# Query projections started eight steps earlier, the last two moved among the narrow attention units, and those units cut to the keys their queries can see

## The chip, the cores and the metric

The kernel runs as one program on the 8 cores of one Trainium2 chip. Each core has five engines that run side by side and meet only at semaphores: PE (TensorE, matrix products into PSUM), DVE (VectorE), ACT (ScalarE), POOL (GpSimd) and SP (SyncE, which here only issues DMAs); POOL issues DMAs too, those that turn f32 in HBM into bf16 on the way. The metric is device microseconds (us) of the slowest core, for one execution. Cores share no work during the run; each has 1,024 of the 8,192 query rows.

## What is computed

The reference is a pre-norm layer. `x` is (2, 4096, 2048).

```
x = x + Attention(layernorm(x))
x = x + FFN(layernorm(x))

Attention:  q_sem, q_geo: 16 heads x 32 each;  k_sem, k_geo: 4 heads x 32;  v: 4 heads x 64
            rope on q_geo and k_geo
            keys and values of positions 0..3071 are averaged in blocks of 64 -> 48 pooled keys
            the last 1,024 positions stay as they are                          -> 1,024 local keys
            softmax((q_sem.k_sem + q_geo.k_geo)/sqrt(32), key position <= query position) @ v @ Wo
FFN:        logits = x @ gate_w (8 experts);  scale = sum of the top two logits
            y = relu(x @ up_w)^2 @ down_w + (x @ expert_weight) * scale
            layernorm(y) * gamma + beta
```

## The kernel before

Each core reads all 4,096 rows of its batch element as 32 tiles of 128 rows, since every row feeds keys, and owns every fourth tile (8 own tiles) for queries. Its work runs in stages.

**Front.** A loop over steps `s`. At step s DVE takes the mean and variance of tile s (`moments`, L865 and L867), ACT makes the reciprocal deviation (`rstd`, L1102 and L1104), and DVE or ACT writes the normalized tile in bf16 (L871 or L1149). PE works two steps behind, on tile s-2: `token_groups` multiplies the tile by pooling weights (16 products of 66 columns, L603, for the 24 remote tiles) and turns own and local tiles by products with the identity (16 of 128 columns, L609); ACT copies each PSUM group out (L1157, L1164). Among these groups stand the projections (`project`, 16 products of 512 columns, L616): two for each own tile (its query halves, at `QFIRST[t]` and the step after) and one for each of the 8 local tiles (keys and values, at `KVSTEP[t]`). DVE scales a query half out of PSUM (L939), POOL applies rope to it (L433 to L438), PE turns the result (L686, the list `b7`) and ACT stores it (L1190). `PLACE` says which step loads which tile. Five buffers (`NX = 5`) hold tiles of x: SP loads tile t when tile t-5 has been normalized. POOL issues the eight DMAs of the query weights wq, each after the norm of one more tile, and then the four of wkv. On PE and ACT the order is one fixed list each; an instruction that waits holds all behind it.

**Pooled products** (`PPSTEP`, L655 to L666): keys and values of the pooled blocks from the pooled x, then a rope of the pooled keys on DVE (L955 to L967).

**Narrow units.** Own tiles 0 to 5 see pooled keys only (48, and one mean over everything for rows that see none: `NKEY` = 49 columns for each of 16 heads). Six units, one a tile: PE scores (L710), DVE mask, row maximum and subtraction (L981, L986, L988), ACT exp (L1206), DVE sum, reciprocal and scaling (L995, L997, L999), PE turning (L724), ACT copies (L1213), PE values (L738), ACT copies (L1218).

**Wide units.** Own tiles 6 and 7 with local keys, in 32 units of one head each (PE L760 to L763, L580, L793), and beside them the output projection of the other tiles (`output_projection`, L537), which needs the weights wo (L474, issued on POOL after the last query projection).

**FFN.** Expert product (L591), up (L832) and down products (L852) and the last norm.

## Time and profile before

| | |
|---|---|
| median of 3 runs | 1456.04 us (1453.87 to 1456.76) |
| the profiled execution's own time | 1457.86 us |
| its span, slowest core (core 2) | 1456.3 us |
| spans of the 8 cores | 1446.5 to 1456.3 us |
| PE busy | 1303.6 us, 90% of the span |
| DVE, ACT, POOL busy | 524.4, 333.1, 230.2 us |

The front, the pooled products and the narrow units take the first 274 us of the span; the wide units follow until about 431, and the FFN fills the rest. A row of a timeline gives the start, the busy time, the engine, the line, the operation and, in brackets, how long the engine had been idle before and what ended that. Times are from the start of the span.

### The profile page before, as it was taken

How to read it: one execution, taken by the hardware profiler on the slowest of the kernel's cores; microseconds unless marked ns; L12 is line 12 of the kernel's file. 1: busy time of each engine (PE TensorE's matmuls, PEld its weight loads, DVE VectorE, ACT ScalarE, POOL GpSimd, SP SyncE). 2: the span in 40 equal slices, each digit the busy share in tenths (PEclk: the TensorE clock that was granted, in tenths of full speed). 3: DMA queues.
4: the chain of work that ended last, by engine and by line, in shares of the span. 5: the costliest groups of instructions: out<-in, count | busy, mean ns of one | idle time of the engine just before them, and what ended most of it. 6: DMA issues, size and time to landing. Idle time of an engine off the chain costs nothing.

```text
span 1456.3 us, 19499 instructions; the slowest of 8 cores (1446.5 to 1456.3 us)
## 1 busy us (share of the span) xinstructions
PE 1303.6 (90%) x7209; PEld 619.0 (43%) x7209; DVE 524.4 (36%) x831; ACT 333.1 (23%) x622; POOL 230.2 (16%) x190
## 2 busy tenths in 40 slices
PE   2259884689989989999999999999999999999997
PEld 1125443344554434444444444444444444444443
DVE  6548636688960000131142132142032032011445
ACT  4447752544642111100100100100100100111211
POOL 1114231044423000000000000000000000000573
PEclk9999996698989999999999999999999999999999
DMA  9999509566639947706705805804803912942234
GB/s 235 264 214 246 170 10 212 76 149 164 167 81 162 166 55 109 123 0 96 136 1 86 142 5 75 143 15 65 152 16 54 155 24 42 161 72 97 99 122 174
DMA packets 73772, 165.15 MB, mean 113 GB/s; under 512 B 34512, under 2 KB 45392, under 8 KB 65360
## 3 DMA queue, kind: packets, MB, share of 16 engines
q0 software_dynamic: 31696, 86.72, 37.6%
q1 hardware_dynamic: 41984, 77.18, 18.2%
q8 instruction: 60, 0.98, 0.3%
q14 instruction: 32, 0.26, 0.1%
HBM read 226.49 MB, written 16.78 MB: 167 GB/s over the span
## 4 chain that ended last, share of the span: by engine, by line
PE 75%; DMA 12%; DVE 5%; issue 4%; ACT 2%; DVEq 0%; POOL 0%; ACTq 0%; SPq 0%; POOLq 0%
PE PSA L852 30%; PE PSA L832 25%; PE PSA L591 6%; PE PSA L616 6%; DMA arena<-wu 6%; PE PSA L537 3%; DMA arena<-xb 3%; DMA arena<-we 2%; DMA arena<-wq 2%; PE PSA L580 1%; DVE arena L1023 1%; PE PSA L609 1%; PE PSA L666 1%; DVE arena L1009 1%; PE PSA L793 1%
## 5 line engine op out<-in xcount | busy, mean ns | idle before, releaser
L832 PE MATMUL PSA<-arena 128*128 128x512 bf16 x2048 | 444.1, 379 | 2.5 <-DMA arena<-wu 1.4
L852 PE MATMUL PSA<-arena 128*128 128x512 bf16 x1952 | 428.7, 379 | 3.6 <-DVE arena L1042 3.6
L832 PEld LDWEIGHTS PSA<-arena 128*128 128x128 bf16 x2048 | 199.9, 98 | 245.8 <-issue 5.8
L852 PEld LDWEIGHTS PSA<-arena 128*128 128x128 bf16 x1952 | 190.8, 98 | 235.1 <-issue 6.6
L1054 DVE TENSOR_TENSOR arena<-PSA,arena 128x512 f32<-128x512 f32 x224 | 154.9, 691 | 252.1 <-PE PSA L852 252.1
L1258 ACT ACTIVATE arena<-PSA 128x1024 bf16<-128x1024 f32 x61 | 62.5, 1024 | 699.0 <-PE PSA L832 699.0
L1042 DVE TENSOR_TENSOR arena<-arena 128x1024 bf16<-128x1024 bf16 x61 | 42.2, 693 | 486.1 <-ACT arena L1258 486.1
L616 PE MATMUL PSA<-arena 128*128 128x512 bf16 x384 | 100.8, 390 | 18.0 <-DMA arena<-wq 15.1
L591 PE MATMUL PSA<-arena 128*128 128x512 bf16 x512 | 113.0, 383 | 3.8 <-DMA arena<-we 3.8
L515 POOL DMA_DIRECT2D arena<-wu x59 | 31.3, 530 | 376.3 <-PE PSA L832 376.3
L865 DVE BATCH_NORM_STATS2 stat<-arena 128x6 f32<-128x512 f32 x128 | 78.9, 679 | 26.8 <-DMA arena<-xb 26.4
L591 PEld LDWEIGHTS PSA<-arena 128*128 128x128 bf16 x512 | 50.3, 99 | 65.0 <-issue 6.5
L509 POOL DMA_DIRECT2D arena<-wd x7 | 6.2, 890 | 393.8 <-PE PSA L852 333.6
L537 PE MATMUL PSA<-arena 128*128 128x512 bf16 x256 | 66.9, 411 | 0.0
L486 POOL TENSOR_TENSOR arena<-arena 128x2048 f32<-128x2048 f32 x8 | 36.1, 4514 | 131.4 <-DVE arena L871 131.4
L616 PEld LDWEIGHTS PSA<-arena 128*128 128x128 bf16 x384 | 33.3, 100 | 45.0 <-issue 22.0
L603 PE MATMUL PSA<-misc,arena 128*128 128x66 bf16 x384 | 26.5, 213 | 28.4 <-DMA misc<-pool 19.1
L609 PE MATMUL PSA<-identb,arena 128*128 128x128 bf16 x224 | 23.6, 241 | 31.3 <-ACT arena L1157 31.3
L520 POOL TENSOR_TENSOR arena<-arena 128x2048 f32<-128x2048 f32 x7 | 31.6, 4517 | 80.9 <-ACT arena L1269 80.9
L1102 ACT ACTIVATE stat<-stat 128x1 f32<-128x1 f32 x48 | 14.3, 299 | 128.3 <-DVE stat L1075 89.4
L1130 ACT ACTIVATE arena<-PSA,stat 128x512 f32<-128x512 f32 x32 | 22.0, 687 | 93.9 <-PE PSA L591 93.9
L1157 ACT CAST arena<-PSA 128x330 bf16<-128x330 f32 (+1 forms) x72 | 37.9, 589 | 23.8 <-PE PSA L603 23.8
(130 smaller groups left out, 927.9 us busy)
## 6 DMA issues: line engine op xcount, KB each, us to landing
arena<-xb SPq DMA_DIRECT2D x40, 1024.0 KB, 10.1
arena<-wu POOLq DMA_DIRECT2D x64, 512.0 KB, 13.9
arena<-wd POOLq DMA_DIRECT2D x8, 4096.0 KB, 31.0
arena<-we POOLq DMA_DIRECT2D x4, 2048.0 KB, 27.0
x1sp<-arena SPq DMA_DIRECT2D x8, 1024.0 KB, 4.0
arena<-x1sp SPq DMA_DIRECT2D x8, 1024.0 KB, 7.1
out<-arena SPq DMA_DIRECT2D x7, 1024.0 KB, 4.8
arena<-wq POOLq DMA_DIRECT2D x8, 512.0 KB, 15.2
```

The source lines that it names most:

```text
L486: e.tensor_tensor(out=xqt[tt % 3], in0=xqt[tt % 3], in1=betv, op=ALU.add).then_inc(s_x1b)
L537: op = e.matmul(pv(512 * bank, 512), OTv[:, k, 128 * tt:128 * (tt + 1)], wov[:, k, 512 * seg:512 * (seg + 1)], start=(k == 0), stop=(k == 7))
L591: op = e.matmul(pv(512 * (i % 4), 512), xn2Tv[:, k, 128 * tt:128 * (tt + 1)], web[c % 2][:, k, :], start=(k == 0), stop=(k == KD - 1))
L609: op = e.matmul(pv(512 * (G % 4) + 128 * i, 128), x[:, 128 * (k0 + i):128 * (k0 + i + 1)], identb[:], start=True, stop=True)
L616: op = e.matmul(pv(512 * bank, 512), xnT[xslot(t)][:, k, :], w[:, k, cols], start=(k == 0), stop=(k == KD - 1))
L832: op = e.matmul(pv(512 * pb, 512), wub[m % NWU][:, k, :], xn2Tv[:, k, 512 * seg:512 * (seg + 1)], start=(k == 0), stop=(k == KD - 1))
L852: op = e.matmul(pv(512 * (4 + c), 512), hblk(8 * p + k)[:, 128 * tt:128 * (tt + 1)], wdb[p % 2][:, k, 512 * c:512 * (c + 1)], start=(p == ...
L865: e.bn_stats(col(bn + 6 * s, 6), part(s)).then_inc(s_bn)
L1042: e.tensor_tensor(out=hblk(m), in0=hblk(m), in1=hblk(m), op=ALU.mult).then_inc(s_hs)
L1054: e.tensor_tensor(out=yv[:, tt, cs], in0=pv(512 * (4 + c), 512), in1=yv[:, tt, cs], op=ALU.add).then_inc(s_y)
L1157: e.copy(out=XP[:, k0:k0 + n, :, 2 * ORDER[t]:2 * ORDER[t] + 2], in_=pv(512 * (G % 4), KINDS * n).rearrange("p (k n c) -> p k n c", k=n, c ...
L1258: e.activation(out=hblk(m), in_=pv(1024 * (m % 2), 1024), func=AF.Relu).then_inc(s_h)
```

## The change

1. **Query weights ahead of x.** wq and wkv are laid out in HBM by partition, so that a DMA reads runs of 8 KB. POOL issues all eight DMAs of wq at once, without waiting for norms. SP loads three tiles of x and one DMA of tables (before: six small ones), and then waits until six of the eight pieces of wq have landed (`d_wqa`) before it loads the fourth tile.
2. **Earlier projections.** Own tiles come at steps 0, 2, 4, 7, 11, 15, 23, 27 instead of 0, 4, 8, 12, 18, 22, 27, 28; the first query projection is at step 3 instead of 11. The projections of the last two own tiles (four halves) leave the front.
3. **Late queries.** These four halves (`late_queries`) and their turning now stand among the narrow units; their rope is on POOL behind the load of wo. The wide scores of units 0 and 1 move ahead of the end of the narrow units.
4. **Visible keys only.** Unit u works on `nk(u)` columns a head: 49, 16, 24, 32, 40, 48 instead of 49 each. Scores use one pair of PSUM banks instead of two. Clearing P moves from DVE (two memsets) to POOL (three, ahead of the load of wo).
5. **Places.** wo lies where the pooled x was, so its load waits for the pooled products; xn2T lies where wq was.

```diff
-        PLACE = {0: 0, 4: 4, 8: 8, 12: 12, 18: 16, 28: 20, 22: 24, 27: 28,
-                 15: 25, 17: 26, 19: 27, 20: 29, 23: 30, 24: 31}
+        PLACE = {0: 0, 2: 4, 4: 8, 7: 12, 11: 16, 15: 20, 23: 24, 27: 28,
+                 6: 25, 9: 26, 13: 27, 17: 29, 19: 30, 21: 31}
...
-        KVSTEP = {15: 19, 17: 20, 19: 23, 20: 24, 22: 25, 23: 28, 24: 29, 27: 30}
-        QFIRST = {0: 11, 4: 13, 8: 15, 12: 17, 18: 21, 22: 26, 27: 31, 28: 33}
+        KVSTEP = {6: 9, 9: 12, 13: 16, 17: 20, 19: 22, 21: 24, 23: 26, 27: 30}
+        QFIRST = {0: 3, 2: 5, 4: 7, 7: 10, 11: 14, 15: 18}
+        LATE = OWN[6:]
...
+        nk = lambda u: NKEY if u == 0 else 8 * (u + 1)
-        wov = av(64, 8 * 2048, BF16).rearrange("p (k c) -> p k c", k=8)
+        wov = av(112, 8 * 2048, BF16).rearrange("p (k c) -> p k c", k=8)
...
# SP
-                if t == 5:
-                    e.dma_start(out=lsb[:], in_=IN['lsrep']).then_inc(d_tab, 16)
...
+                if t == 2:
+                    e.dma_start(out=tabs, in_=IN['tabs']).then_inc(d_tab, 16)
+                    e.wait_ge(d_wqa, 96)
...
             for tt in range(3):
+                e.wait_ge(s_q, (14, 16, 16)[tt])
                 e.dma_start(out=xqt[tt], in_=IN['xb'][512 * tt:512 * tt + 128]).then_inc(d_xq[tt], 16)
# POOL
             for i in range(8):
-                wait_norm(e, i)
                 e.dma_start(out=wqb[:, 2 * i:2 * i + 2, :],
-                            in_=IN['wq'][2 * i:2 * i + 2].rearrange("k p c -> p k c")).then_inc(d_wq, 16)
+                            in_=IN['wq'][:, 2048 * i:2048 * (i + 1)].rearrange("p (k c) -> p k c", k=2),
+                            max_dma_last_dim=8192).then_inc(d_wqa if i < 6 else d_wqb, 16)
...
-                if s in (9, 10, 11, 12):
-                    i = s - 9
+                if s in (3, 4, 5, 6):
+                    i = s - 3
...
-            e.wait_ge(s_q, 16)
+            e.wait_ge(s_pp, 2)
+            for i in range(3):
+                e.memset(PN3[i][:, :, :], 0.0).then_inc(s_pz)
             e.dma_start(out=wov, in_=IN['wo'].rearrange("k p c -> p k c")).then_inc(d_wo, 16)
+            query_rope(6)
             e.wait_ge(s_kv, LKEY)
-            e.wait_ge(s_pp, 2)
             e.dma_start(out=web[0], in_=IN['we'][:, :, 0:512].rearrange("k p c -> p k c")
                         ).then_inc(d_we[0], 16)
+            query_rope(7)
# PE
+            def late_queries(n, seg):
+                t, i = OWN[n], 2 * n + seg
+                if i == 12:
+                    e.wait_ge(s_te, gbase[t + 1])
+                elif i == 13:
+                    e.wait_ge(s_kp, 1)
+                else:
+                    e.wait_ge(s_qf, i - 1)
+                project(t, wqb, slice(512 * seg, 512 * seg + 512), 3 - seg, range(KD), s_q)
...
+            late_queries(6, 0)
...
             for a in range(6 + 3):
                 if a < 6:
+                    narrow_scores(a)
+                if a == 0:
+                    late_queries(6, 1)
...
+                if a == 2:
+                    late_queries(7, 0)
+                if a == 7:
+                    wide_scores(1)
...
+                if a == 4:
+                    late_queries(7, 1)
...
+                if a == 6:
...
+                    wide_scores(0)
# DVE, narrow units
             for a in range(6 + 1):
+                if a in (1, 3, 5):
+                    queries(*((6, 1), (7, 0), (7, 1))[a // 2], (2, 3, 2)[a // 2])
...
-                        out=sN[u % 2], in0=pv(1024 * (u % 2), 1024).rearrange("p (h c) -> p h c", h=H)[:, :, 0:NKEY],
+                        out=sN[u], in0=pv(0, 1024).rearrange("p (h c) -> p h c", h=H)[:, :, 0:nk(u)],
...
+                if a == 0:
+                    queries(6, 0, 3)
```

How the order moves, at the three places that matter. First SP's list from its start, before: five tiles of x go out without a wait and the sixth waits for a norm.

```order
L364 DMA arena<-xb 128x2048
L368 DMA arena<-xb 128x2048 x4
L368 DMA arena<-xb 128x2048 [waits s_xn_dve]
L370 DMA lsb<-lsrep 128x16
L371 DMA misc<-qtc 128x128
```

The same place in the changed kernel:

```order
L377 DMA arena<-xb 128x2048
L381 DMA arena<-xb 128x2048 x2
L383 DMA misc<-tabs 128x785
L381 DMA arena<-xb 128x2048 [waits d_wqa]
L381 DMA arena<-xb 128x2048
L381 DMA arena<-xb 128x2048 [waits s_xn_dve] x3
```

Tiles 3 and later now stand behind six pieces of wq; on POOL the eight DMAs of wq have lost their waits.

Second, PE's list from its start, before: L603 pools a tile, L609 turns an own tile, L616 is a projection.

```order
L603 MATMUL PSA<-misc,arena 128x66 x16
L609 MATMUL PSA<-identb,arena 128x128 x16
L603 MATMUL PSA<-misc,arena 128x66 x64
L609 MATMUL PSA<-identb,arena 128x128 x16
L603 MATMUL PSA<-misc,arena 128x66 x64
L609 MATMUL PSA<-identb,arena 128x128 x16
L603 MATMUL PSA<-misc,arena 128x66 x6
L616 MATMUL PSA<-arena 128x512 x5
```

The changed kernel (L617 pools, L623 turns, L630 is a projection):

```order
L617 MATMUL PSA<-misc,arena 128x66 x16
L623 MATMUL PSA<-identb,arena 128x128 x16
L617 MATMUL PSA<-misc,arena 128x66 x6
L630 MATMUL PSA<-arena 128x512 x5
L617 MATMUL PSA<-misc,arena 128x66 x5
L630 MATMUL PSA<-arena 128x512 x5
```

The first projection stood behind nine tiles and now stands behind one and the first group of the next.

Third, PE from the pooled products into the narrow units, before (L666 is the last pooled product, L686 the turning of queries, L693 the mean of V, L710 the scores, L724 the turning of P, L738 the values):

```order
L666 MATMUL PSA<-arena 128x384 x64
L686 MATMUL PSA<-identb,arena 128x128 x16
L693 MATMUL PSA<-arena,ematb 64x256 x8
L694 MATMUL PSA<-arena,ematb 64x256
L710 MATMUL PSA<-arena 128x49 x48
L724 MATMUL PSA<-identb,arena 128x128 x8
L710 MATMUL PSA<-arena 128x49 x16
L724 MATMUL PSA<-identb,arena 128x128 x8
```

The changed kernel (L769, L787, L672, L684, L701 in the same roles, L630 the late projections, L661 their turning):

```order
L769 MATMUL PSA<-arena 128x384 x64
L630 MATMUL PSA<-arena 128x512 x16
L672 MATMUL PSA<-arena 128x49 x16
L630 MATMUL PSA<-arena 128x512 x16
L672 MATMUL PSA<-arena 128x16 x16
L787 MATMUL PSA<-arena,ematb 64x256 x8
L788 MATMUL PSA<-arena,ematb 64x256
L672 MATMUL PSA<-arena 128x24 x16
L684 MATMUL PSA<-identb,arena 128x128 x8
L630 MATMUL PSA<-arena 128x512 x16
L672 MATMUL PSA<-arena 128x32 x16
```

The turning and the mean of V no longer stand ahead of the first scores; one late projection does, and the others stand between scores.

## Rows read from the trace of the kernel before

**Rows 1.** The page: span, and busy us of each engine with share.

```profile
span 1456.3 us, 19499 instructions; the slowest of 8 cores (1446.5 to 1456.3 us)
PE 1303.6 (90%) x7209; PEld 619.0 (43%) x7209; DVE 524.4 (36%) x831; ACT 333.1 (23%) x622; POOL 230.2 (16%) x190
```

**Rows 2.** Stretches: length, busy us (and count) by engine, TensorE clock, DMA share, GB/s.

```profile
2.00:89.00 87.00, 17.11 (x198) 13.19 (x198) 45.89 (x79) 39.60 (x78) 9.18 (x14) 1.00 1.01 263
89.00:215.00 126.00, 110.76 (x858) 59.96 (x858) 81.20 (x132) 82.99 (x176) 42.46 (x61) 0.99 0.58 145
96.00:167.00 71.00, 63.07 (x514) 34.93 (x510) 61.86 (x99) 49.46 (x106) 28.65 (x37) 1.00 0.82 212
230.00:235.00 5.00, 3.16 (x17) 1.95 (x17) 3.08 (x7) 1.73 (x4) 0.00 (x0) 0.64 1.01 172
236.30:268.50 32.20, 9.46 (x148) 6.31 (x141) 29.70 (x36) 13.29 (x23) 0.00 (x0) 0.50 1.06 181
```

**Rows 3.** The chain that ended last: start, us, what.

```profile
22.21 27.44 DMA arena<-xb
...
62.88 26.17 DMA arena<-wq
```

**Rows 4.** Groups by line, 0 to 217: shapes xcount | busy us, mean ns | idle before.

```profile
L616 PE MATMUL PSA<-arena 128*128 128x512 bf16 x384 | 100.8, 390 | 18.0 <-DMA arena<-wq 15.1 <-ACT arena L1172 2.8
L865 DVE BATCH_NORM_STATS2 stat<-arena 128x6 f32<-128x512 f32 x128 | 78.9, 679 | 26.8 <-DMA arena<-xb 26.4
L939 DVE TENSOR_TENSOR arena<-PSA,sv 128x512 bf16<-128x512 f32 x16 | 11.0, 688 | 53.5 <-PE PSA L616 26.3 <-PE PSA L679 26.0 <-PE PSA L686 1.1
L1157 ACT CAST arena<-PSA 128x330 bf16<-128x330 f32 (+1 forms) x72 | 37.9, 589 | 23.8 <-PE PSA L603 23.8
L1149 ACT ACTIVATE arena<-arena,stat 128x2048 bf16<-128x2048 f32 x12 | 25.1, 2093 | 1.7
```

**Rows 5.** Timeline of PE.

```profile
89.19 2.29 PE L616 MATMUL PSA<-arena 128*128 128x512 bf16 x5 [15.09 <-DMA arena<-wq]
...
95.89 1.24 PE L616 MATMUL PSA<-arena 128*128 128x512 bf16 x5
...
215.09 1.93 PE L655 MATMUL PSA<-arena 128*48 128x256 bf16 x16
...
217.37 10.56 PE L666 MATMUL PSA<-arena 128*128 128x384 bf16 x64
...
274.29 0.58 PE L760 MATMUL PSA<-arena 64*128 64x512 bf16 x1 [1.91 <-ACT arena L1218]
...
275.50 3.60 PE L537 MATMUL PSA<-arena 128*128 128x512 bf16 x8
```

**Rows 6.** Timeline of DVE in the front.

```profile
96.66 2.46 DVE L865 BATCH_NORM_STATS2 stat<-arena 128x6 f32<-128x512 f32 x4
...
131.09 2.46 DVE L865 BATCH_NORM_STATS2 stat<-arena 128x6 f32<-128x512 f32 x4
...
135.34 2.46 DVE L865 BATCH_NORM_STATS2 stat<-arena 128x6 f32<-128x512 f32 x4
...
139.34 2.46 DVE L865 BATCH_NORM_STATS2 stat<-arena 128x6 f32<-128x512 f32 x4
```

**Rows 7.** Timeline of DVE, pooled rope and narrow units.

```profile
228.04 0.96 DVE L955 TENSOR_TENSOR arena<-PSA,ocm 128x768 f32<-128x768 f32 x1 [12.01 <-PE PSA L666]
...
230.64 0.81 DVE L967 CAST arena<-kgeo 32x48 bf16<-32x48 f32 x4
...
235.97 0.29 DVE L973 TENSOR_TENSOR wgl<-wgf,wgh 128x128 bf16<-128x128 f32 x1 [2.25 <-ACT wgh L1198]
236.31 0.97 DVE L981 TENSOR_TENSOR arena<-PSA,nmk 128x784 f32<-128x784 f32 x1
...
267.53 0.98 DVE L999 TENSOR_TENSOR arena<-arena,stat 128x784 bf16<-128x784 bf16 x1
```

**Rows 8.** DMA issues, 0 to 300: engine, op xcount, KB each, us to landing.

```profile
arena<-wo POOLq DMA_DIRECT2D x1, 4096.0 KB, 39.7
```

More of the change, by code:

```diff
@@ L131, in host_core_inputs @@
     d = dict(shared)
+    tabs = np.concatenate([rows(cos, own), rows(spm, own), rows(cos, local), rows(spm, local),
+                           d.pop("lsrep"), d.pop("vscale")], axis=1)
+    late = np.concatenate([nmask.reshape(128, 6 * NKEY), d.pop("own_col"), d.pop("wg")], axis=1)
     d.update(
@@ new lines, in narrow_scores, with narrow_transposes @@
+            def narrow_scores(u):
+                if u >= 1:
+                    e.wait_ge(s_na, u)
+                for m in range(8):
+                    for half in range(2):
+                        ps = slice(64 * half, 64 * half + 64)
+                        op = e.matmul(pv(512 * half + 64 * m, nk(u)), QTv[ps, m, 128 * u:128 * u + 128],
+                                      KT2[ps, m // 4, LW:LW + nk(u)], start=True, stop=True)
+                op.then_inc(s_ns)
+            def narrow_transposes(u):
+                e.wait_ge(s_nn, u + 1)
+                for g in range(2):
+                    if u >= 1:
+                        e.wait_ge(s_nte, 2 * (u - 1) + g + 1)
+                    for i in range(4):
+                        c = 4 * g + i
+                        op = e.matmul(pv(512 * (4 + g) + 128 * i, 128),
+                                      PN[u].rearrange("p h c -> p (h c)")[:, 128 * c:128 * c + 128],
+                                      identb[:], start=True, stop=True)
+                    op.then_inc(s_nt)
@@ new lines, in narrow_values @@
+            def narrow_values(u):
+                e.wait_ge(s_nte, 2 * u + 2)
+                if u >= 1:
+                    e.wait_ge(s_no, 2 * u)
+                else:
+                    e.wait_ge(s_vme, 2)
+                for half in range(2):
+                    for jj in range(2):
+                        for par in range(2):
+                            ps = slice(64 * par, 64 * par + 64)
+                            kvh, c = 2 * jj + half, 4 * half + 2 * jj
+                            op = e.matmul(pv(512 * (6 + par) + 256 * jj, 256, 64 * half, 64 * half + 64),
+                                          V2v[ps, 8, 64 * kvh:64 * kvh + 64], PTN[u % 2][ps, c:c + 2, :],
+                                          start=True, stop=True)
+                op.then_inc(s_nv)
@@ new lines, in wide_scores @@
+            def wide_scores(n):
+                j, m, half = 6 + n // 16, n % 16 // 2, n % 2
+                ps = slice(64 * half, 64 * half + 64)
+                q = QTv[ps, m, 128 * j:128 * j + 128]
+                if n >= 1:
+                    e.wait_ge(s_wm, n)
+                for i in range(wloc(n) // 4):
+                    e.matmul(pv(512 * i, 512), q, KT2[ps, m // 4, 512 * i:512 * i + 512], start=True,
+                             stop=(i < wloc(n) // 4 - 1))
+                e.matmul(pv(512 * i, 512), identb[:], wmk[:, 512 * (j - 6):512 * (j - 5)], start=False, stop=True)
+                e.matmul(pv(128 * wloc(n), NPOOL), q, KT2[ps, m // 4, LW:KTW], start=True, stop=True
+                         ).then_inc(s_ws)
@@ L743, in tensor_program @@
-            e.wait_ge(s_na, 6)
+                    narrow_scores(a)
+                if a == 0:
+                    late_queries(6, 1)
+                if a == 1:
+                    e.wait_ge(s_v, LKEY)
+                    e.wait_ge(d_em, 16)
+                    for m in range(LKEY):
+                        e.matmul(pv(3072, 256, 0, PKEY), ematb[:, 64:128], V2v[:, m, :], start=(m == 0), stop=False)
+                    e.matmul(pv(3072, 256, 0, PKEY), ematb[0:NPOOL, 0:64], V2v[0:NPOOL, 8, :],
+                             start=False, stop=True).then_inc(s_vm)
@@ L968, in vector_program @@
                                       ).then_inc(s_kp)
-            for i in range(2):
-                e.memset(PN[i][:, :, :], 0.0).then_inc(s_zero)
-            e.wait_ge(s_wgh, 1)
-            e.tensor_tensor(out=wgl[:], in0=wgf[:], in1=wgh[:], op=ALU.subtract).then_inc(s_wgl)
             for a in range(6 + 1):
+                if a in (1, 3, 5):
+                    queries(*((6, 1), (7, 0), (7, 1))[a // 2], (2, 3, 2)[a // 2])
                 if a < 6:
@@ L1029, in vector_program @@
                     second_norm(tt)
+                if a == 1:
+                    residual(0, 0, 6)
                 tt, seg = side(a, 0)
-                if tt is not None:
+                if tt is not None and a >= 1:
                     residual(tt, seg, 6 + seg % 2)
```

348 lines of the change are left out of this document (164 added, 184 removed).

## The prediction

> **What bounds the kernel now.** The page comes first: PE is busy 90% of a span of 1456.3 us, so time is to be had only where PE stands idle [rows 1]. The stretches show where that is [rows 2]. From 2 to 89 us PE works 17.1 of 87 us, DVE 45.9 and ACT 39.6, while the 16 DMA engines are full (share 1.01). From 89 to 215, the rest of the front, PE works 110.8 of 126. In the narrow units, 236.3 to 268.5, DVE works 29.7 of 32.2 and PE 9.5. The chain names the first wait: x until 50 us, then wq until 89 [rows 3]; the PE row behind it ends an idle of 15.1 us [rows 5]. So before 89 DMAs bound, then PE, then (pooled products apart) DVE. The change touches all three stretches; the wide units and the FFN keep their order, and I carry them over.
>
> **The start.** How fast do DMAs bring bytes? 263 GB/s times 87 us is 22.9 MB as written; wq and the pooling table, 4.6 MB of it, are read as f32 of twice the size, so 27.5 MB were read, 316 GB/s [rows 2]. In the changed kernel three tiles of x (3.1 MB), the tables (0.4), the pooling table (0.8) and six pieces of wq (6.3) must land before SP goes on: 10.7 MB, 34 us, so at about 36 us. The last two pieces (2.1 MB) share the engines with tiles 3 to 7 (5.2 MB). With even shares they need 4.2 MB of traffic and land at 36 + 13 = 49; if the tiles go first, 7.3 MB and 59. The last piece before took 26.2 us with tiles in flight [rows 3], which speaks for the later end, but it had other pieces ahead of it. I take 51: the first projection starts there instead of at 89.2 [rows 5], with 3 steps behind it instead of 11.
>
> On this the Trainium skill has a rule (DMA: Bandwidth & Descriptors, Queues, rings and completion order): each DMA engine goes round the queues that have work, a packet from each. By that rule the shares are even and the start would be 49; the 26.2 us row by itself would make it 59.
>
> **The front from there to the pooled products (215.1 before [rows 5]).** What each engine has left to do at 51, from the two stretches before 215 [rows 2]:
> - PE: 17.1 + 110.8 = 127.9, less 64 late products at 100.8/384 = 0.26 us (16.8) [rows 4], less some 3 for tile 0: 108.
> - DVE: 45.9 + 81.2 = 127.1, less three tiles already measured (3 x 4 x 0.68 = 8.2), their two norms, the memsets at the start (some 5), less four scalings of 0.69 (2.8) [rows 4]: 111.
> - ACT: 39.6 + 83.0 = 122.6, less the copies of tile 0, its first deviations and four copies of late queries (some 9): 113.
>
> All x and weights of the front are 47.3 MB, 150 us at 316 GB/s, so the stream would end at about 152; it is no longer the bound. Three engines with 108 to 113 us each are. None can be full all the time, as each waits for the others at every step. The row that shows two at once is 96 to 167, where PE has 63.1 and DVE 61.9 of 71 us, 89 and 87% [rows 2]. At 87%, ACT's 113 take 130. Added is the first projection at the low clock: five of its products took 2.29 us at 89.2 and 1.24 at 95.9 [rows 5], so sixteen cost 3.4 more. And behind the last tile only its own chain is left (ACT's norm of 2.1 [rows 4], three groups, their copies), some 6 us, of which half is not yet in the 130. Sum: 51 + 130 + 3.4 + 3 = 187.4, say 188. **Front: -27.**
>
> Both ends. DVE's tiles follow each other at 4.00 us where no projection holds them (135.34 to 139.34) and at 34.43/7 = 4.92 where each step has one (96.66 to 131.09) [rows 6]. Tiles 4 to 31 are 28: 51 + 3.4 + 112 + 6 = 172, or 51 + 3.4 + 138 + 6 = 198. Of the 31 steps from step 3 on, 20 hold a projection, nearly all of the first ten, so the middle it is: 188 is a pace of 4.56.
>
> **The narrow stage.** Before, the last pooled product ends at 227.9 (217.37 + 10.56), the first mask on DVE starts at 236.3, its last scaling ends at 268.5, and the first output projection starts at 275.5, 47.6 after the pooled products [rows 5, 7].
> - Head, 8.4 before. The pooled rope needs DVE from 228.0 to 231.45, 3.4 [rows 7]; a late projection of some 4 (sixteen products at 1.24/5 [rows 5]) lies beside it, then scores: 4.3 to 4.8. -3.8. Turning, the mean of V and the memsets had filled the rest; they leave this path.
> - Narrower rows. 784 elements take 0.97 [rows 7], 512 take 0.69 [rows 4], 1.03 ns an element. Units 1 to 5 drop 528, 400, 272, 144 and 16 elements in each of five operations, 1360 x 5 x 1.03 ns = 7.0. -7.0.
> - Added on DVE: four scalings at 0.69 and the low half of the gate weights, 0.29 [rows 7]. +3.1.
> - New waits: DVE scales half (7,0) and then (7,1), each just after a late projection that PE can start only behind the turning of P. By the durations above DVE comes some 1.8 and 1.0 too early at the full clock, and 3.4 more for each at the low one. The clock was at 0.64 as early as 230 to 235, with PE busy 3.2 of 5, and at 0.50 for all the narrow units [rows 2]; the late projections fill much of that idle time. One at each clock: +6.2. Ends: +2.8 and +9.6.
> - Tail: PE's first output projection came 7.0 behind the last scaling. Two wide scores now stand inside it and are saved behind it: -1.
>
> Sum: -3.8 - 7.0 + 3.1 + 6.2 - 1 = -2.5; ends -5.9 and +0.9, and if neither wait comes, -8.7. **Narrow stage: -3.**
>
> **What I cost at nothing, and its cover.** wo is issued only after the pooled products and three memsets on POOL. A memset of this size on POOL has no row; its bounds are nothing and, like DVE's 0.97 over 784 elements [rows 7], some 1.3 us each; I take 3 for the three. With the landing time of before, 39.7 [rows 8], wo is there at +43, and the wide units ask for it at 47.6 - 2.5 = +45. The cover is only 2 us: each microsecond that the narrow stage gains beyond some 5 is lost to this wait, unless the load is quicker with fewer tiles beside it. The fourth piece of wkv stands on POOL behind the first rope, at about 62; the first key projection is at step 9, near 80. The reload of x for the residual waits for the late projections, but is used in the wide units only. Table loads, six before, are one.
>
> **Sum.** 1457.9 - 27 - 3 = 1428 against the profiled execution's own time, which is 1.8 over the median: **1426**.
>
> **Rivals.**
> - *Coupled steps* (24 in 100): DVE waits for each projection, PE for the next tile, and the pace stays at 4.92. For it: DVE stood idle 53.5 us ahead of its 16 scalings [rows 4]; against it: eleven of the steps have none. Front ends at 198, time 1436.
> - *Even flow* (22): 4.00 a tile, front ends at 172, and the clock stays up in the narrow stage: 1410. For it: the work behind one tile is lighter than before; against it: ACT needs 113 us in all, with 2.1 us norms [rows 4] in a fixed order among its copies.
> - *The clock* (5), the slower side. PE's busy share in the front falls from 88% to 108/137, 79%, in short bursts. If it drops to 1.2 GHz in the front, each of 20 projections costs 3.4 more. All of them make PE's work 175, 199 at 88%, so the front ends at 250 and the time is 1488; from about 12 of them on nothing is gained. For it: the 0.64 of 230 to 235; against it: 1.00 in 96 to 167 [rows 2]. The Trainium skill (TensorE: Matmul & The Clock Gate, HAM oscillation) tells of loops that fall to the low clock at every wait for data; by that rule this case would be the likelier one.
> - *No gain* (5): wq starts late (59 or more), the pace is 4.92 and wo or wkv is late besides: within 10 us of before, in part within the bound.
> - *The forecast* (44), 1419 to 1434.
>
> **How the numbers follow.** What can be told from no change is 0.2%, 3 us. The range leaves out the clock, most of no gain, and the outer ends of the two other rivals: 1409 to 1444. Faster 0.92 (forecast, both rivals, some of no gain), same 0.03, slower 0.05.
>
> **What would show it.** Right: the first projection at 48 to 58; the pooled products at 180 to 197; PE, DVE and ACT each above 75% busy between; five widths of the DVE rows in the narrow stage and two idles ahead of its scalings; no wait for wo above 3 us; wide units and FFN as long as before. Wrong: a stretch of the front with a clock below 0.9, an idle of PE that ends with wkv or x after 60 us, or a wide stage longer than 157 us.

## The result, and the profile after

The changed kernel takes 1448.99 us (median), the kernel before 1455.13 beside it on the same chip; the ratio is 0.9958 with an interval of 0.9947 to 0.9969. A second measurement on another chip gave 0.9948 (0.9934 to 0.9962). So it is faster by 6 to 7.5 us, where 30 were forecast, and it lies outside the range of 1409 to 1444. Some executions are slower, with a low clock on the cores of one die; the medians here and below are of all executions, the ratios and intervals leave those out.

The page of the profiled execution shows no gain at all: the slowest core is as long as before, 1456.3 [rows 1].

```profile
span 1456.3 us, 19357 instructions; the slowest of 8 cores (1437.2 to 1456.3 us)
PE 1312.1 (90%) x7078; PEld 621.3 (43%) x7209; DVE 518.5 (36%) x829; ACT 328.5 (23%) x622; POOL 230.3 (16%) x193
```

```profile
core 0: 1456.3 us, clock 0.952
core 1: 1451.3 us, clock 0.954
...
core 4: 1437.2 us, clock 0.963
```

In this one execution cores 0 to 3 had a lower clock, cores 0 and 1 in the last 90 us of the FFN, which the change doesn't touch; so rows of after are read here from core 4. For sizes I average over the eight cores, and take each stage's start from the first row of its line. The second execution of the same kernel (own time 1450.75) stands beside the first:

| mean of 8 cores, us | before | after | after, again |
|---|---|---|---|
| first projection | 88.5 | 46.1 | 46.2 |
| pooled products, first | 213.8 | 201.9 | 202.9 |
| pooled products, length | 12.7 | 15.0 | 14.4 |
| narrow stage (to the first output projection) | 47.4 | 49.4 | 49.1 |
| wide units (to the first expert product) | 155.6 | 157.3 | 157.3 |
| FFN to the end | 1021.2 | 1024.9 | 1020.2 |
| span | 1450.7 | 1448.4 | 1443.8 |

So against 27 us forecast for the front 11 to 12 came; the pooled products and the narrow stage each lost about 2, and the wide units 1.7. From before to the second execution: -10.9 + 1.7 + 1.7 + 1.7 - 1.0 = -6.8 us, the gain that the ratios show.

The stretches of core 4: length, busy us (and count) by engine, clock, DMA share, GB/s.

```profile
2.00:44.70 42.70, 3.23 (x38) 2.69 (x39) 12.52 (x19) 6.25 (x15) 5.55 (x11) 1.00 1.03 209
44.70:197.90 153.20, 115.50 (x955) 64.01 (x956) 112.88 (x189) 113.89 (x239) 39.98 (x61) 0.88 0.69 212
80.00:90.00 10.00, 4.06 (x28) 2.22 (x29) 7.36 (x12) 1.84 (x4) 3.49 (x4) 0.66 1.01 302
...
150.00:180.00 30.00, 18.46 (x165) 10.02 (x161) 25.31 (x45) 25.33 (x52) 5.86 (x12) 0.84 0.69 219
180.00:198.00 18.00, 11.08 (x95) 6.43 (x96) 5.80 (x12) 15.29 (x32) 2.02 (x5) 0.69 0.09 15
```

The second row is the front that was forecast: DVE 112.9 and ACT 113.9 us of work, as reckoned (111 and 113), but in 153 us, not in 137. And the clock, 0.99 from 89 to 215 before [rows 2], is 0.88. The timeline of PE on core 4 shows where it waits and starts slowly:

```profile
44.72 2.29 PE L630 MATMUL PSA<-arena 128*128 128x512 bf16 x5 [19.68 <-DMA arena<-wq]
...
85.94 1.01 PE L630 MATMUL PSA<-arena 128*128 128x512 bf16 x2 [7.35 <-DMA arena<-wkv]
...
183.60 2.29 PE L630 MATMUL PSA<-arena 128*128 128x512 bf16 x5 [1.08 <-ACT arena L1260]
...
192.09 0.27 PE L654 MATMUL PSA<-identb,arena 128*128 128x128 bf16 x2 [2.10 <-POOL arena L444]
...
195.71 0.84 PE L617 MATMUL PSA<-misc,arena 128*128 128x66 bf16 x10 [0.28 <-ACT arena L1253]
197.87 3.58 PE L758 MATMUL PSA<-arena 128*48 128x256 bf16 x16 [1.32 <-ACT arena L1253]
...
201.80 10.56 PE L769 MATMUL PSA<-arena 128*128 128x384 bf16 x64
```

Two waits are new. One is for wkv. The other is the turning of keys (L654), for POOL's rope; the list of PE's waits from 90 to 198 gives its sum (us, times, longest):

```profile
PE PSA L654 <- POOL arena L444: 11.9, 5, 2.9
PE PSA L623 <- ACT arena L1253: 5.7, 3, 3.4
PE PSA L630 <- ACT arena L1260: 3.6, 4, 1.1
```

Before, the same turning (L679) stood at the end of its step, behind the groups of the tile, and never waited; now `turn` stands ahead of the first group, and all of the step waits behind it. And the first pooled product, 1.93 us before [rows 5], takes 3.58: PE comes to it from idles and a clock of 0.69 (180 to 198). In e12 below, with a PE that is busier ahead of it, it takes 1.91.

The narrow stage on DVE, core 4 (POOL's rows in the same place behind them):

```profile
216.89 0.97 DVE L1041 TENSOR_TENSOR arena<-PSA,lates 128x784 f32<-128x784 f32 x1 [0.63 <-PE PSA L672]
...
222.38 0.82 DVE L1048 TENSOR_TENSOR arena<-arena,stat 128x256 f32<-128x256 f32 x1
223.13 0.96 DVE L1060 TENSOR_REDUCE stat<-arena 128x16 f32<-128x784 bf16 x1
...
224.54 1.82 DVE L1064 TENSOR_TENSOR arena<-arena,stat 128x784 bf16<-128x784 bf16 x1
...
233.47 0.69 DVE L977 TENSOR_TENSOR arena<-PSA,sv 128x512 bf16<-128x512 f32 x1 [4.11 <-PE PSA L630]
...
244.96 0.69 DVE L977 TENSOR_TENSOR arena<-PSA,sv 128x512 bf16<-128x512 f32 x1 [2.80 <-PE PSA L630]
...
247.67 1.59 DVE L1048 TENSOR_TENSOR arena<-arena,stat 128x768 f32<-128x768 f32 x1
...
252.60 0.96 DVE L1064 TENSOR_TENSOR arena<-arena,stat 128x768 bf16<-128x768 bf16 x1
```

```profile
223.07 1.16 POOL L442 TENSOR_TENSOR arena<-arena,misc 128x512 bf16<-128x512 bf16 x1
224.37 1.15 POOL L444 TENSOR_TENSOR arena<-arena 128x512 bf16<-128x512 bf16 x1
...
247.30 1.16 POOL L442 TENSOR_TENSOR arena<-arena,misc 128x512 bf16<-128x512 bf16 x1
```

The head is 216.89 - 212.36 (201.80 + 10.56) = 4.5 us (forecast 4.3 to 4.8). From the first mask to the last scaling it is 253.56 - 216.89 = 36.7, where 32.2 - 7.0 + 3.1 + 6.2 = 34.5 were forecast: the two waits are 4.11 + 2.80 = 6.9, and three operations are longer beside POOL by 0.4, 0.8 and 0.6. The tail is 7.7, forecast 6.0.

### The profile page after: what moved, and what is told of

Its sections match the earlier page's. It is cut to its first block, busy times and chain, and to the rows that moved or that the text cites. A ratio compares the mean times of both kernels' runs of the same rounds, so it can differ in the third digit from the quotient of the medians.

```text
span 1456.3 us, 19357 instructions; the slowest of 8 cores (1437.2 to 1456.3 us)
## 1 busy us (share of the span) xinstructions
PE 1312.1 (90%) x7078; PEld 621.3 (43%) x7209; DVE 518.5 (36%) x829; ACT 328.5 (23%) x622; POOL 230.3 (16%) x193
## 4 chain that ended last, share of the span: by engine, by line
PE 74%; DMA 12%; DVE 6%; issue 5%; ACT 2%; POOL 1%; DVEq 0%; ACTq 0%; POOLq 0%; SPq 0%
PE PSA L911 31%; PE PSA L891 25%; PE PSA L605 6%; DMA arena<-wu 5%; PE PSA L630 4%; PE PSA L551 3%; DMA arena<-wq 2%; DMA arena<-we 2%; DMA arena<-wkv 1%; DVE arena L1088 1%; DVE stat L924 1%; PE PSA L594 1%; DVE arena L1074 1%; PE PSA L769 1%; ACT arena L1253 1%
## 5 line engine op out<-in xcount | busy, mean ns | idle before, releaser
L891 PEld LDWEIGHTS PSA<-arena 128*128 128x128 bf16 x2048 | 200.1, 98 | 244.7 <-issue 4.6
L911 PEld LDWEIGHTS PSA<-arena 128*128 128x128 bf16 x1952 | 193.7, 99 | 244.1 <-issue 45.4
L1109 DVE TENSOR_TENSOR arena<-arena 128x1024 bf16<-128x1024 bf16 x61 | 42.2, 692 | 482.9 <-ACT arena L1342 482.9
L630 PE MATMUL PSA<-arena 128*128 128x512 bf16 x365 | 103.5, 416 | 35.9 <-DMA arena<-wq 20.4
L605 PEld LDWEIGHTS PSA<-arena 128*128 128x128 bf16 x512 | 49.9, 98 | 63.1 <-issue 3.7
L630 PEld LDWEIGHTS PSA<-arena 128*128 128x128 bf16 x384 | 35.5, 105 | 67.9 <-issue 45.8
L500 POOL TENSOR_TENSOR arena<-arena 128x2048 f32<-128x2048 f32 x8 | 36.1, 4514 | 96.1 <-DVE arena L930 96.1
L617 PE MATMUL PSA<-misc,arena 128*128 128x66 bf16 x384 | 24.1, 205 | 24.3 <-DMA misc<-pool 19.2
L1253 ACT CAST arena<-PSA 128x330 bf16<-128x330 f32 (+1 forms) x72 | 36.7, 590 | 14.0 <-PE PSA L617 13.8
L930 DVE TENSOR_SCALAR arena<-arena,stat 128x2048 bf16<-128x2048 f32 (+1 forms) x28 | 38.4, 1370 | 3.8 <-ACT stat L1171 3.7
```

What stands on the lines that cost most here:

```text
L500: e.tensor_tensor(out=xqt[tt % 3], in0=xqt[tt % 3], in1=betv, op=ALU.add).then_inc(s_x1b)
L605: op = e.matmul(pv(512 * (i % 4), 512), xn2Tv[:, k, 128 * tt:128 * (tt + 1)], web[c % 2][:, k, :], start=(k == 0), stop=(k == KD - 1))
L630: op = e.matmul(pv(512 * bank, 512), xnT[xslot(t)][:, k, :], w[:, k, cols], start=(k == 0), stop=(k == KD - 1))
L891: op = e.matmul(pv(512 * pb, 512), wub[m % NWU][:, k, :], xn2Tv[:, k, 512 * seg:512 * (seg + 1)], start=(k == 0), stop=(k == KD - 1))
L911: op = e.matmul(pv(512 * (4 + c), 512), hblk(8 * p + k)[:, 128 * tt:128 * (tt + 1)], wdb[p % 2][:, k, 512 * c:512 * (c + 1)], start=(p == ...
L930: e.tensor_scalar(out=dst, in0=src, scalar1=col(mv_c(i)), scalar2=col(rs_c(i)), op0=ALU.subtract, op1=ALU.mult).then_inc(s_xd)
```

## The experiments

**Theories.** *Waits*: the front lost its gain at two places, wkv and the turned keys, and the rest at the late projections. *Clock*: PE's idle time lets the clock fall, and the cold products cost the gain. *Busiest engine*: with DVE and ACT at 113 us each the front can't be shorter, whatever waits are removed. All kernels are compared with the kernel before on their own chip, whose median was 1450.29, 1449.67, 1456.12 and 1456.21 in the four groups; so means of the cores are the finer comparison within a few us. The stages in the table are such means, each from one execution; the two of the changed kernel differ by 1.0 at the pooled products.

| | us | ratio to before (interval) | pooled products, first | narrow | first expert product |
|---|---|---|---|---|---|
| after | 1448.99 | 0.9958 (0.9947-0.9969) | 201.9 | 49.4 | 423.6 |
| e1 wkv early | 1441.43 | 0.9918 (0.9889-0.9947) | 195.2 | 48.9 | 415.7 |
| e2 keys turned later | 1438.84 | 0.9910 (0.9876-0.9943) | 195.3 | 49.0 | 415.6 |
| e3 late queries sooner | 1441.53 | 0.9931 (0.9906-0.9955) | 200.8 | 45.3 | 415.9 |
| e4 all keys | 1446.03 | 0.9966 (0.9946-0.9986) | 199.5 | 51.6 | 420.5 |
| e5 the three edits | 1430.66 | 0.9864 (0.9849-0.9878) | 191.6 | 44.7 | 407.2 |
| e6 three, all keys | 1433.25 | 0.9888 (0.9873-0.9903) | 189.9 | 48.8 | 408.8 |
| e7 three, PE busier | 1435.18 | 0.9881 (0.9864-0.9898) | 192.5 | 45.0 | 406.5 |
| e8 three, one tile late | 1432.03 | 0.9872 (0.9857-0.9887) | 195.2 | 42.2 | 406.6 |
| e9 three, ACT - 3 norms | 1429.96 | 0.9814 (0.9799-0.9830) | 186.0 | 44.4 | 400.9 |
| e10 three, ACT - 6 norms | 1426.27 | 0.9797 (0.9782-0.9812) | 187.3 | 44.8 | 400.5 |
| e11 three, x not held | 1442.57 | 0.9900 (0.9885-0.9916) | 200.2 | 44.7 | 415.4 |
| e12 after, PE busier | 1446.52 | 0.9930 (0.9918-0.9943) | 200.4 | 48.9 | 415.4 |
| e13 e9, PE busier | 1432.51 | 0.9840 (0.9825-0.9855) | 188.6 | 44.7 | 402.3 |
| e14 e10, one tile late | 1432.94 | 0.9841 (0.9828-0.9854) | 193.6 | 42.5 | 405.9 |
| e15 after again | 1449.01 | 0.9948 (0.9934-0.9962) | 202.9 | 49.1 | 423.7 |

**e1: the four DMAs of wkv right behind those of wq.**

```diff
# POOL, ahead of the load of emat
+            for i in range(4):
+                e.dma_start(out=wkvb[:, 4 * i:4 * i + 4, :], ...)
...
-                if s in (3, 4, 5, 6):
-                    wait_norm(e, s)
-                    e.dma_start(out=wkvb[:, 4 * i:4 * i + 4, :], ...)
```

> The changed kernel with the four DMAs of wkv issued on POOL right behind those of wq, without waits for norms. Theory W (waits: in the changed kernel PE stood 7.4 us for wkv at step 9, cores that reached it early gained most): the wait goes, the pooled products start 5 to 8 us earlier than in the changed kernel, time some 5 to 7 us below it (ratio to the kernel before 0.991 to 0.992 instead of 0.9958). Theory S (saturation: PE, DVE and ACT have 108 to 113 us each, a wait taken away at one step comes back at a later one): less than 2 us. A side effect that would speak for neither: 4.2 MB more in flight while tile 3 is loaded, so the first projection starts up to 6 us later.

The wait is gone, at no cost to the first projection (45.7), and the pooled products come 6.7 us earlier. PE's waits on core 4 from 50 to 198 (in the kernels with these lines moved, L652 is the turning of keys and L621 that of a tile):

```profile
PE PSA L652 <- POOL arena L444: 11.9, 5, 2.9
PE PSA L621 <- ACT arena L1251: 7.8, 4, 3.4
```

**e2: keys turned one step later.**

```diff
-        ktstep = lambda t: KVSTEP[t] + 2
+        ktstep = lambda t: KVSTEP[t] + 3
```

> The changed kernel with the turning of each local tile's keys one step later (three steps behind the projection instead of two). In the changed kernel this turning stands at the head of its step on PE and waited for the rope on POOL five times, 11.9 us in all on one core. Theory W: these waits go, and with them some of the clock loss behind them; pooled products 5 to 10 us earlier, ratio about 0.990 to 0.992. Theory S: the waits are slack that PE would spend waiting for ACT anyway; under 2 us, and PE's idle time shows at ACT's copies instead.

The pooled products come 6.6 us earlier. The wait of 11.9 on core 4 has shrunk to 0.5, while wkv is waited for as before. But part of it has come back as waits for ACT, which the second theory had asked for: from 50 to 198 the projections wait 7.3 us in place of 3.6, and the pooling of tiles (L617) 7.2 in place of 3.3.

```profile
PE PSA L630 <- ACT arena L1260: 7.3, 6, 1.7
PE PSA L617 <- ACT arena L1253: 7.2, 4, 3.9
PE PSA L630 <- DMA arena<-wkv: 7.2, 1, 7.2
...
PE PSA L654 <- POOL arena L444: 0.5, 1, 0.5
```

**e3: the last two late projections sooner.**

```diff
+                if a == 2:
+                    late_queries(7, 0)
                 if 0 <= a - 2 < 6:
                     narrow_transposes(a - 2)
-                if a == 2:
-                    late_queries(7, 0)
+                if a == 3:
+                    late_queries(7, 1)
...
-                if a == 4:
-                    late_queries(7, 1)
```

> The changed kernel with the late projection (7,0) ahead of the first turning of P and (7,1) one unit sooner. In the changed kernel DVE stood 4.1 and 2.8 us ahead of the two scalings, and the stretch from the pooled products to the first output projection was 49 us, against 47.6 before. Theory N (the narrow stage lost its gain to these two waits): both go, stretch 42 to 44 us, time 5 to 7 us lower, ratio 0.991 to 0.992. Rival: the tail behind the last unit (values, copies, the load of wo issued behind the pooled products) sets the end; then DVE is done sooner but the first output projection waits for wo, and under 2 us are gained.

The narrow stage is 4.1 us shorter (45.3, short of the 42 to 44 expected), with the front 1.1 shorter. On DVE (core 4) the first scaling no longer waits, and one idle of 3.8 is left behind the second late projection, which still runs at the low clock:

```profile
228.35 0.69 DVE L977 TENSOR_TENSOR arena<-PSA,sv 128x512 bf16<-128x512 f32 x1
...
236.46 0.82 DVE L1041 TENSOR_TENSOR arena<-PSA,lates 128x640 f32<-128x640 f32 x1 [3.76 <-PE PSA L672]
```

**e4: all 49 columns in every narrow unit** (`nk = lambda u: NKEY`).

> The changed kernel with all six narrow units 49 columns wide again. Five operations of five units get their 1360 elements a partition back, 7.0 us of DVE work. If DVE sets the pace of the narrow stage: 6 to 7 us slower than the changed kernel, ratio about 1.000. If the two waits for late projections set it (theory N), the wider units hide in them, and it is 2 to 4 us slower.

The narrow stage is 2.2 us longer, the time the same within the intervals. Of the 7.0 us that narrower rows take from DVE, little reaches the end in the changed kernel: DVE only comes to the late projections sooner and waits there.

**e5: e1, e2 and e3 together.**

> All three edits together: wkv behind wq, the turning of keys a step later, the late projections of the last tile sooner. Against the changed kernel's 0.9958 they gave 0.0040, 0.0048 and 0.0027 of the kernel before's time one by one, 5.8, 7.0 and 3.9 us. Theory of the separate waits: each wait cost its own time, the sum is 16.7 us, ratio 0.984, the pooled products start near 188 on the average of the cores. Rival, ACT bounds the front: its 113 us (105.9 of 140 busy between 60 and 200 already) leave no room for both front edits, together they give little more than one, the pooled products start at 193 or later and the ratio is 0.988 or more. In that case ACT is above 85% busy from 60 to the pooled products.

1430.66, 19 us below before. The pooled products come at 191.6, 10.3 earlier than in the changed kernel, where 6.7 + 6.6 = 13.3 would be the sum: the rival's share is 3 us. The time falls 3 us less than by the sum of the ratios. So both theories hold a part: the waits cost their own time, and in the later part of the front the busiest engines have little room left. Over the whole of it they have more: ACT was busy 81% from 60 to 188, where the rival asked for 85. From 140 to 180 on core 5 DVE is busy 36.1 and ACT 35.5 of 40 us:

```profile
140.00:180.00 40.00, 26.07 (x230) 15.04 (x229) 36.12 (x64) 35.51 (x77) 8.99 (x18) 0.80 0.70 201
```

PE's time from the first projection to the pooled products (mean of the cores, from the changed kernel to e5) shows what the two waits had been worth. Its waits for wkv and for POOL's rope fell from 19.6 to 1.7 us; its waits for ACT rose from 15.1 to 27.4 and those for DVE from 0.8 to 2.4; and its busy time fell from 119.4 to 113.9 at equal work, as the clock rose from 0.84 to 0.89. So most of the two waits came back as others, and about half of what was won is PE's work done at a higher clock: these runs don't separate the cost of the waits from that of the clock behind them.

**e6: the three edits with all columns.**

> The three edits, but every narrow unit works on all 49 columns a head. By the prediction's price narrower rows are worth 7.0 us of DVE; in the changed kernel alone putting them back cost about nothing by the ratio (0.9966 against 0.9958) and 2.6 us in the narrow stage. Theory that late projections and their copies set the pace of the narrow stage and hide the width: 1 to 3 us slower than the three edits with visible keys. Rival, that only the two waits hid it: 5 to 7 us slower, since those waits are shorter now.

2.6 us slower, the narrow stage 4.1 longer: with shorter waits more of the 7.0 shows. The intervals touch, so the size is known to a microsecond or two only.

**e7: the three edits, each pooling product issued twice.**

```diff
-                    for i in range(n):
+                    for i in [i for i in range(n) for _ in range(2)]:
```

> The three edits, with each of the 66-column pooling products issued twice (384 more products, some 384 x 0.06 = 23 us of work for PE at the full clock, with the same result). It asks what bounds the front and whether PE's idle time is what lowers the clock. Theory that DVE and ACT bound and PE only follows: pooled products at most 3 us later, and the granted clock between 60 and 200 rises from about 0.87 to 0.95 or more. Theory that PE's own work, slowed by the clock, bounds the front: with a clock that rises, earlier by up to 5 us; with a clock that stays, later by 8 to 25 us.

The added products keep PE busy 10.6 us longer (33.4 for 22.8 with all pooling of tiles, core 4, 44 to 200), not the 23 that was reckoned, and they cost 0.9 us at the pooled products. So PE's work hardly bounds the front. The clock rose little (from 0.90 to 0.93 between 60 and 188, mean of the cores), less than the theory asked; the ratio is 0.0017 higher, with intervals that touch.

**e8: the three edits, own tile 6 projected in the front** (`QFIRST` gets `23: 26`, `LATE = OWN[7:]`; its two late projections, turnings and rope leave the narrow stage).

> The three edits, but the queries of own tile 6 are projected in the front, at steps 26 and 27, and only those of tile 7 among the narrow units. The front gets 32 products (8.4 us of PE), two scalings (1.4 us of DVE) and two copies (1.2 us of ACT) more; the narrow stage loses as much, the late projection ahead of the first scores and one more beside the first mask among it. Theory that late queries are hidden in the narrow stage but not in the front: 3 to 6 us slower than the three edits. Rival, that ACT and DVE bound the front and PE has room there: the pooled products come 1 to 2 us later, the narrow stage is 3 to 4 us shorter, so it is 1 to 3 us faster.

The front is 3.6 us longer, the narrow stage 2.5 shorter, the time the same. Neither side's number came.

**e9: three normalizations from ACT to DVE.**

```diff
-        on_act = [t not in TURNED and ...
+        on_act = [t not in (24, 28, 31) and t not in TURNED and ...
```

> The three edits, and the normalization of tiles 24, 28 and 31 on DVE (1.40 us each there) in place of ACT (2.09 and 0.30). In the run of the three edits ACT stands idle for hardly more than a microsecond at a time from 141 us to the pooled products. Theory that ACT bounds the second half of the front: 3 x 2.4 = 7.2 us less on it, 3 x 1.25 = 3.8 more on DVE, which has some 10 us free behind its last tile; the pooled products come 3 to 6 us earlier than with the three edits (191.6 on the mean of the cores), ratio about 0.983. Rival, that the rate is that of the chain tile by tile (DVE, ACT, PE) or of the clock: within 1.5 us.

The pooled products come 5.6 us earlier, at 186.0. The rival asked for 1.5 at most; ACT's 7.2 us less come out almost whole, so ACT's work held this front. The clock from 60 to 188 rose with it, 0.90 to 0.93, and its share is not separated. The same stretch of core 5:

```profile
140.00:180.00 40.00, 27.07 (x251) 15.52 (x252) 36.83 (x62) 32.69 (x76) 7.85 (x20) 0.87 0.60 190
```

**e10: six of them.**

> The three edits, and the normalization of six tiles (18, 22, 24, 28, 30, 31) on DVE in place of ACT: 14.3 us less on ACT, 7.5 more on DVE. DVE was busy 18.3 of 20 us between 140 and 180 with the three edits, so by the theory that the busiest engine bounds, DVE now does: its tiles end some 4 to 6 us later than the 181 of before, the pooled products come at 187 to 190, no better than with three tiles moved or 1 to 2 us worse. Rival, that ACT alone matters: another 4 us or more earlier than with three.

187.3, 1.3 us later than with three: the forecast of the busiest engine, which is DVE now (38.5 of 40):

```profile
140.00:180.00 40.00, 27.46 (x240) 15.48 (x238) 38.47 (x62) 28.23 (x70) 9.99 (x18) 0.84 0.61 207
```

Its time is the lowest of all, 29.9 us below before, but not told apart from e9's: the intervals overlap, and its wide units happened to be 1.9 us shorter.

**e11: the three edits without SP's wait for wq** (`e.wait_ge(d_wqa, 96)` removed).

> The three edits without SP's wait for six pieces of wq: five tiles of x load at once, wq lands later. Before 47 us DVE stood idle 25.7 us for the fourth tile in the changed kernel. Theory that the early start of the projections is what pays: the first projection comes at 55 to 60 instead of 45.4, PE's work of the front starts later, pooled products 3 to 8 us later. Rival, that DVE and ACT bound the front: they start on tiles 3 and 4 some 15 us earlier, the projections have slack, and the pooled products come 2 to 6 us earlier.

The first projection comes at 63.5 in place of 45.4 and the pooled products 8.6 us later, though DVE starts on its tiles earlier. Loading x behind wq is worth 8.2 us to the first expert product:

```profile
63.75 2.29 PE L627 MATMUL PSA<-arena 128*128 128x512 bf16 x5 [37.37 <-DMA arena<-wq]
```

**e12: the changed kernel, pooling products twice.**

> The changed kernel with each of the 66-column pooling products issued twice, and nothing else. In the changed kernel the cores whose clock between 60 and 190 was 0.87 to 0.88 reached the pooled products at 198 to 199, those at 0.84 at 203 to 204, those at 0.75 at 206 to 207. Theory that the low clock behind PE's waits costs the front 3 to 8 us on the mean core: with PE busier the clock rises to 0.92 or more on all of them, the pooled products come at 196 to 199 on the mean (201.9), the time falls by 2 to 5 us. Rival, that the clock is only a sign of the waits and costs nothing by itself: pooled products within 1.5 us or later by up to 5, from the added work.

Against the changed kernel in e15, on another chip whose kernel before took the same time: pooled products 2.5 us earlier and, at a higher clock, 12.7 long as before the change, not 14.4; the wide units take 153.4 in place of 157.3; the FFN is 2.8 longer. The time is 2.5 us lower, with intervals that touch. Both expectations are met in part only: the pooled products come at 200.4, where 196 to 199 was the theory's number and 1.5 us off 201.9 the rival's, and the clock from 60 to 200 is 0.89 for 0.85 on the mean core, not 0.92. The wide units of core 0 in e12:

```profile
263.10:415.80 152.70, 136.75 (x1138) 71.78 (x1156) 124.56 (x219) 75.78 (x190) 59.83 (x14) 0.94 0.60 146
```

and in e15:

```profile
269.00:426.30 157.30, 141.88 (x1137) 73.99 (x1155) 124.22 (x219) 75.74 (x190) 59.87 (x14) 0.89 0.56 141
```

The work is the same; the clock is 0.94 against 0.89, PE is busy 5.1 us less, and the stage is 4.6 shorter. That the doubling in the front does this is not shown: in e7 against e5 the wide units took 155.5 for 156.0, in e13 against e9 156.3 for 155.5.

**e13: e9 with the pooling products twice.**

> The three edits, three normalizations moved from ACT to DVE, and each pooling product issued twice. The clock between 60 and 188 was 0.91 to 0.94 in the version without the doubling. Theory that a low clock still costs the front (as in the changed kernel, where the doubling gave about 2 us there): pooled products 1 to 3 us earlier than 186.0, clock 0.94 or more. Rival, that at this clock DVE, ACT and PE bound in turn and the added 10 us of PE's work are no longer free: 1 to 3 us later.

The clock between 60 and 188 rose from 0.93 to 0.96 on the mean core (0.93 to 0.99), and yet the pooled products come 2.6 us later: the rival's number. Once DVE and ACT have little idle time left, the added work costs more than the clock gives.

**e14: e10 with own tile 6 in the front.**

> The three edits, six normalizations moved from ACT to DVE, and the queries of own tile 6 projected in the front. Against the version with six moved and both tiles late (pooled products 187.3, narrow stage 44.8): theory that the move among the narrow units is worth what it frees in the front: the front 2 to 4 us longer, the narrow stage 2 to 3 shorter, the whole within 1.5 us. Rival, that late queries pay because the front is full: 3 us or more slower.

The front ends 6.3 us later (the theory had 2 to 4), the narrow stage is 2.3 shorter, the ratio is 0.0044 higher (6 us): the rival's number. The late queries of this tile are worth their place.

**e15: the changed kernel again.**

> The changed kernel unchanged, beside the others on this chip. Its ratio was 0.9958 with 20 runs of each. If the size of the gain is settled it lies within 0.9945 to 0.9970 again, and the pooled products come at 199 to 203 on the mean of the cores; if the cores with a clock of 0.75 in its first profile were chance, the mean is nearer 199.5, and the ratio nearer 0.994.

0.9948, within the first band, and pooled products at 202.9: the 201.9 of the first execution was no chance of its slow cores.

## Why the prediction was wrong

The front was forecast to need 137 us from the first projection to the pooled products, and it needed 153 to 157. The order of the terms below is that of the prediction.

- **The start**: forecast 51, measured 46.1, earlier than even the lower end, 49, which stood for even shares between the queues. Of the two ends that one is the nearer.
- **Work left in the front** (108, 111, 113): held for DVE and ACT (112.9, 113.9). PE had 115.5, since its products were slower: 416 ns for one of 512 columns against 390 [rows 4], 320 of them, 8 us; on the mean core it had 118 to 119.
- **The 87% efficiency, and 188**: this step failed. 153 us were needed from the first projection on core 4 (156 to 157 on the mean core), where ACT's 113.9 are 74%. The figure was read from a stretch in which no turning of keys waited at the head of a step [rows 2]. Two waits with a place and a cause, worth 6.7 and 6.6 us alone and 10.3 together (with the clock behind them), weren't in it:
  - *wkv at nothing*. The cover was reckoned from the issue of the fourth piece (62) to the first key projection (80). The issue came at 70.2, as it waits for the norm of tile 6, and x from tile 3 on comes only behind wq (DVE's idle before 47.51 is 25.72 us); and then the transfer took 15.6. Those would have fitted in the cover of 18: issued at 62 the piece would have landed at 77.6, and PE came for it at 78.6 (85.94 - 7.35). So what was off is the time of the issue, by 8 us.
  - *The turning of keys*. The move from the end of a step to its head is part of the change (`turn(turns[g])` stands ahead of group g in PE's list), and I didn't price it. POOL's rope is a chain of four behind ACT's copies, and PE reaches the turning before it is done in five of eight cases.
- **"Each waits for the others"**: without the two waits the front ends at 191.6. That this is near 188 is luck. The projections start at 45.4, 5.6 us sooner than reckoned; taking off the prediction's own 3.4 and 6, the 28 tiles follow each other at 4.89 us, which is the pace of the *coupled steps* rival (4.92) and not the 4.56 of the forecast. With three of ACT's norms moved it is 4.66 (186.0 from 46.1). So ACT's work holds a good part of this pace; that DVE and PE waiting for each other does, as the rival had it, is not shown.
- **The clock** (5 in 100, as the slower side): it came, and neither its chance nor its size fitted. It fell to 0.88 on core 4 and to 0.74 to 0.88 between 60 and 200 over the cores; four groups of five products took 2.29 us on core 4, the first of them at the start, where 1.24 is the time at the full clock [rows 5]. The two cores at 0.75 reached the pooled products at 206 and 207, those at 0.87 and 0.88 at 198 to 199. The Trainium skill (TensorE: Matmul & The Clock Gate, HAM oscillation) tells of a loop whose clock falls at every wait for data, and the rows of this case agree: 0.66 in the stretch with the wait for wkv. What the low clock cost is known in part only. e12 gave back 2.5 us in the front and 1.7 in the pooled products, with the added products paid for and the clock still at 0.89; and of e5's gain in the front about half is PE's work at a higher clock. In the wide units the clock was 0.90 before and 0.89 after on the mean core; by the price of e12 and e15 (153.4 us at 0.93, 157.3 at 0.89) I estimate 0.5 to 1 us of their 1.7. It was a part of the loss: the rival had priced all 20 projections cold, at 62 us.
- **Narrow stage** (-3; measured +1.7 to +2): the head held, and narrower rows and added work held as durations. The waits for the late projections were sized about right (6.2, measured 6.9). What failed: POOL beside DVE (1.9), which I had costed at nothing, and the tail (7.7 for 6.0). Taken the other way: e3 took 4.1 us from the stage by moving two projections, which a sum over DVE's durations doesn't show.
- **wo**: held. It was issued at 215.2 and took 32.1 (39.7 before [rows 8]), so it lay there 14 us before it was wanted:

```profile
arena<-wo POOLq DMA_DIRECT2D x1, 4096.0 KB, 32.1
```

- **Wide units and FFN carried over**: the FFN held within a microsecond in the second execution. The wide units are 1.7 longer, 157.3, just over the mark of 157 that the prediction had set. With the clock below 0.9 in the front and PE's idle for wkv after 60 us, all three of its marks of being wrong came.

Added up against the forecast of -30, on the mean core and in the second execution: 16.1 us in the front (213.8 - 27 = 186.8 for 202.9; 10.3 of it are the two waits with the clock behind them, and with ACT relieved the rest is gone), 1.7 in the pooled products, 4.7 in the narrow stage, 1.7 in the wide units, less 1.0 that the FFN gave: 23.2, the difference between 30 and 6.8. The *coupled steps* rival gave 198 for the end of the front, which is what core 4 shows (201.9 on the mean core), but there the two waits are in it; its pace is that of e5, without them.

## What to carry to other kernels

When a change starts a stage earlier, list everything that was hidden behind the old start (here a weight load of 15.6 us and a rope on POOL) and price each one's issue *and* its landing against the new time of need. An efficiency read from a stretch of the kernel before holds for its order of waits alone; where an instruction that waits moves from the end of a step to its head, all behind it wait too. Don't add up waits as gains: here most of 19.6 us of them came back at another engine. Once such waits are gone, look for the engine with no idle left: moving three of ACT's norms to DVE gave 5.6 us, six gave no more.

## What the hardware showed that I had not expected

- **DVE beside POOL.** DVE's scaling of 784 bf16 elements takes 1.82 us while POOL multiplies, and 0.98 before the change, when POOL is idle there (the mean of six); the subtraction of 256 elements 0.82, against 0.42 for the other operations of that width. The sum over one input, 0.96, between them is not lengthened. The Trainium skill (SBUF — State Buffer, SBUF: two separate sides) says that a DVE operation with two SBUF inputs and a POOL operation that reads SBUF lock each other out of a shared pair of ports; the trace agrees.
- **The clock of a stage differs between kernels that do the same work in it.** The wide units of core 0 took 152.7 us at 0.94 (e12) and 157.3 at 0.89 (e15); DVE was busy 124 us in both, PE 136.8 and 141.9. The two kernels differ in the front alone, but the same edit changed the wide units by 0.5 us less and 0.8 more in its two other pairs. What sets the clock there is open.
